# Moving the loading and preparation of the weights into a radix sort of the edge lists

**Trace summary.** One profiled execution on the slowest core, in us unless ns is written; L12 is line 12 of the kernel. 1 busy time (PEld: TensorE's weight loads), 2 busy tenths in 40 slices (PEclk: granted clock), 3 DMA queues, 4 the chain that ended last, 5 costly groups with the idle time before them and its releaser, 6 DMA issues. The chain is left out here.

```text
span 6685.8 us, 99821 instructions
## 1 busy us (share of the span) xinstructions
PE 4417.7 (66%) x20833; PEld 3171.4 (47%) x20833; DVE 4422.3 (66%) x12127; ACT 2636.3 (39%) x6493; POOL 4703.4 (70%) x4787
## 2 busy tenths in 40 slices
PE   4777555398998999989989989100008890005998
PEld 2322111277886767767767767100007770004666
DVE  6766555677888875558867766455436666666776
ACT  0333222255664223332235555344433332333555
POOL 0777677376777877778877757677677776776664
PEclk9766555599998999999999999555559995557999
DMA  1000100267996549984589976788778984557998
GB/s 19 2 2 2 12 2 2 64 202 233 308 308 201 144 148 305 313 280 142 144 308 398 393 248 202 258 306 305 216 206 284 309 301 140 155 156 263 368 354 290
DMA packets 559142, 1385.89 MB, mean 207 GB/s; under 512 B 162837, under 2 KB 321234, under 8 KB 559042
## 3 DMA queue, kind: packets, MB, share of 16 engines
q0 software_dynamic: 206240, 498.61, 25.9%
q1 hardware_dynamic: 296066, 578.31, 25.6%
q10 hardware_dynamic: 56736, 308.03, 11.4%
HBM read 913.84 MB, written 470.69 MB: 207 GB/s over the span
## 5 line engine op out<-in xcount | busy, mean ns | idle before, releaser
L1115 POOL DMA_INDIRECT in_n<-seg_d,ends_d x1955 | 1901.3, 973 | 678.8 <-issue 572.8
L1171 ACT COPY xT_n<-ps_n 128x512 f32<-128x512 f32 x975 | 509.1, 594 | 1366.2 <-PE ps_n L1132 1366.2
L1145 PE MATMUL ps_n<-w_g,xT_n 128*128 128x256 f32 x3128 | 767.9, 396 | 50.9 <-DVE u_n L1255 50.2
L1184 ACT ACTIVATE u_n<-u_n,scale_n 128x256 f32<-128x256 f32 x1564 | 796.5, 595 | 1.4 <-ACT u_n L1184 1.4
L1145 PE MATMUL ps_n<-w_root,xT_n 128*128 128x256 f32 x3128 | 758.6, 393 | 48.9 <-DVE u_n L1274 48.9
L1145 PEld LDWEIGHTS ps_n<-w_g,xT_n 128*128 128x128 f32 x3128 | 588.4, 195 | 181.6 <-issue 97.0
L1145 PEld LDWEIGHTS ps_n<-w_root,xT_n 128*128 128x128 f32 x3128 | 582.3, 193 | 175.4 <-issue 93.9
L1274 DVE TENSOR_TENSOR u_n<-ps_n,in_n 128x512 f32<-128x512 f32 x588 | 402.2, 684 | 380.2 <-DMA in_n<-seg_d,ends_d 248.4
L614 POOL DMA_INDIRECT sorted_lo<-outrec_lo,to_lo x400 | 388.7, 972 | 222.0 <-ACT to_lo L550 200.1
L1132 PE MATMUL ps_n<-ident,in_n 128*128 128x128 f32 x3910 | 487.1, 275 | 84.0 <-DVE in_n L1235 44.5
L994 PE MATMUL ps_e<-acc_e,carry_d 128*128 128x260 f32 x8 | 3.3, 503 | 785.6 <-DVE acc_e L914 784.9
(11 more groups left out here) (366 smaller groups left out, 9872.0 us busy)
## 6 DMA issues: line engine op xcount, KB each, us to landing
in_n<-x SPq DMA_DIRECT2D x195, 768.0 KB
in_n<-x SPq DMA_DIRECT2D x130, 780.0 KB
x<-u_n ACTq DMA_DIRECT2D x130, 768.0 KB
y<-u_n ACTq DMA_DIRECT2D x130, 768.0 KB
in_n<-y SPq DMA_DIRECT2D x130, 768.0 KB
seg_d<-acc_e SPq DMA_DIRECT2D x600, 130.0 KB
seg_d<-res_e SPq DMA_DIRECT2D x400, 130.0 KB, 3.0
x<-u_n ACTq DMA_DIRECT2D x65, 780.0 KB
```

Source lines behind the costliest of these rows:

```text
L1115: pool.indirect_dma_start(out=inp[s][0][0:pp, q, :], out_offset=None, in_=ins[0][0][:, :], in_offset=bass.IndirectOffsetOnAxis(ap=o.ends[0 ...
L1145: last = pe.matmul(out_ps[0:pp, g, q * D:(q + 1) * D], xT[:, s % 2, g, z:z + pp], matrix[:, c, :], start=(bias is None and c == 0), stop=( ...
L1171: last = act.copy(xT[:, s % 2, g, 0:m * D], turn_ps[:, g, 0:m * D])
L1184: last = act.activation(u[s][0:pp, q, 0:D], u[s][0:pp, q, 0:D], ACT.Identity, bias=scale[0:pp, s, q, 1:2], scale=scale[0:pp, s, q, 0:1])
```

**Starting point.**

- time, median of 3: 6693.01 us (6691.95 to 6695.97)
- profiled execution, its own time: 6687.54 us
- its span: 6685.8 us
- mean granted TensorE clock: 0.806
- TensorE busy: 4417.7 us (66%)
- VectorE busy: 4422.3 us (66%)
- ScalarE busy: 2636.3 us (39%)
- GpSimd busy: 4703.4 us (70%)
- HBM read, written: 913.84 MB, 470.69 MB

**Reference program.**

```python
# layer 0: mean over neighbours
out = relu(agg @ W_l.T + b_l + x @ W_r.T) + h
# layer 1: twice; h is a mean over the edges of relation r, W[r] is block-diagonal (64 blocks of 4x4)
out = x @ root + bias
for r in range(16):
    out = out + einsum('nbi,bio->nbo', h[r].reshape(N, 64, 4), W[r]).reshape(N, d)
# layer 2
h = x @ W + b
# layer 3: graph convolution, then attention
xw = x @ W2
e = leaky_relu((xw @ a_src)[src] + (xw @ a_dst)[dst], 0.2)
```

**Change tried.** The tiles for the raw weights move to a scope that lasts until the end of the second sort pass. The load instructions leave the first block and are issued in the "lo" pass, on the same queue, behind the loads of the edge lists. The arithmetic leaves the first block too: the loop over 50 rounds of the "hi" pass becomes 13 loops of four rounds (the last of two) on VectorE and TensorE, and between two loops stands one piece of it. ScalarE and GpSimd keep one loop over 50 rounds. The first block keeps GpSimd's constants and VectorE's eight small operations on `sel`.

```diff
-                dve.wait_ge(load[0].sem, load[0].base)
-
-                link(dve, dve.tensor_scalar(w_raw[:, :, :, :], w_raw[:, :, :, :], 0.5, None, ALU.mult))
...
-                link(dve, dve.tensor_copy(vb[:, :], bc[:, 1, 0:D]))
...
+                        load_weights(sp)
...
+                splits = [(0, ROUNDS)]
+                tp = None
                 if digit:
+                    splits = [(a, min(a + 4, ROUNDS)) for a in range(0, ROUNDS, 4)]
+                    tp = tmp.enter_context(nc.psum_tensor("tp", [P, 2, 512], F32))
...
+                    for part_no, (a, b) in enumerate(splits):
+                        with dve.Fori(a, b) as i:
...
+                        if digit:
+                            weights_on_vector(dve, part_no, tp)
...
+                    for part_no, (a, b) in enumerate(splits):
+                        with pe.Fori(a, b) as i:
...
+                        if digit:
+                            weights_on_tensor(pe, part_no, tp)
```

More of the change, by code:

```diff
@@ L175, in link @@
             eng.wait_ge(chain.sem, chain.base)
-        with ExitStack() as tmp:
[L179 to L196, removed]
-            block = tmp.enter_context(nc.Block(no_gpsimd_drain=True))
[L199 to L229, removed]
@@ new lines, in gnn_kernel @@
+        LISTS = 2
+        base_hi = sb("base_hi", [P, LISTS, D])
+        end_row = sb("end_row", [P, LISTS * 2, 256], I32)
+        wt = ctx.enter_context(ExitStack())
+        w_raw = sb("w_raw", [P, 2, C2, D], F32, wt)
+        att_col = sb("att_col", [P, 2, C2], F32, wt)
+        att_bc = sb("att_bc", [P, 2, C2, P], F32, wt)
+        w2t = sb("w2t", [P, C2, D], F32, wt)
+        rel_raw = sb("rel_raw", [96, 2, 1024], F32, wt)
+        rel_hi = sb("rel_hi", [96, 2, 1024], BF16, wt)
+        rel_mid = sb("rel_mid", [96, 2, 1024], BF16, wt)
@@ new lines, in gnn_kernel, with load_weights @@
+        rel_lo = sb("rel_lo", [96, 2, 1024], BF16, wt)
+        b_raw = sb("b_raw", [3, 2, D], F32, wt)
+        b_part = sb("b_part", [3, 3, 2, D], BF16, wt)
+        sel = sb("sel", [P, 6], F32, wt)
+        names = ("bias2", "b2")
+        b_dram = (A["L1_gnn_bias2"], A["L3_gnn_b2"])
+        plain = {"root1": "L1_gnn_root1", "root2": "L1_gnn_root2", "l2": "L2_gnn_W",
+                 "g1": "L3_gnn_W1", "g2": "L3_gnn_W2"}
+        w_load, rel_load = load[2], load[3]
+        def load_weights(sp):
+            loads = 0
+            for i, n in enumerate(("L0_gnn_W_l", "L0_gnn_W_r")):
+                sp.dma_start(w_raw[:, i], A[n].rearrange("(c p) n -> p c n", p=P)).then_inc(w_load.sem, 16)
+                loads += 1
+            for n, src in plain.items():
+                sp.dma_start(mats[n][:, :, :], A[src].rearrange("(c p) n -> p c n", p=P)).then_inc(w_load.sem, 16)
+                loads += 1
+            for i, n in enumerate(("L3_gnn_att_src", "L3_gnn_att_dst")):
+                for c in range(C2):
+                    sp.dma_start(att_col[:, i, c:c + 1], A[n][c * P:(c + 1) * P].rearrange("(p a) -> p a", a=1)).then_inc(w_load.sem, 16)
+                    loads += 1
+            sp.dma_start(b_l0[:, 0:D], A["L0_gnn_b_l"].rearrange("(a d) -> a d", a=1).broadcast_to([P, D])).then_inc(w_load.sem, 16)
+            sp.dma_start(b_l1[:, :], A["L1_gnn_bias1"].rearrange("(a d) -> a d", a=1).broadcast_to([P, D])).then_inc(w_load.sem, 16)
+            sp.dma_start(b_l2[:, :], A["L2_gnn_b"].rearrange("(a d) -> a d", a=1).broadcast_to([P, D])).then_inc(w_load.sem, 16)
+            sp.dma_start(b_g1[:, :], A["L3_gnn_b1"].rearrange("(a d) -> a d", a=1).broadcast_to([P, D])).then_inc(w_load.sem, 16)
+            loads += 4
+            for i in range(2):
+                for k in range(3):
+                    sp.dma_start(b_raw[k:k + 1, i, :], b_dram[i].rearrange("(a d) -> a d", a=1)).then_inc(w_load.sem, 16)
+                    loads += 1
+            for i, n in enumerate(("L1_gnn_W1", "L1_gnn_W2")):
+                for k in range(3):
+                    for j in range(4):
+                        sp.dma_start(rel_raw[32 * k:32 * k + RELS, i, j * D:(j + 1) * D].rearrange("r (b o) -> r b o", o=4),
+                                     A[n].rearrange("r b i o -> i r b o")[j]).then_inc(rel_load.sem, 16)
+            w_load.close(16 * loads)
+            rel_load.close(16 * 24)
@@ new lines, in gnn_kernel @@
+        w_marks = {}
+        def weights_on_vector(dve, part_no, tp):
+            if part_no == 0:
+                dve.wait_ge(w_load.sem, w_load.base)
+                link(dve, dve.tensor_scalar(w_raw[:, :, :, :], w_raw[:, :, :, :], 0.5, None, ALU.mult))
+                link(dve, dve.tensor_scalar(b_l0[:, 0:D], b_l0[:, 0:D], 0.5, None, ALU.mult))
+                for i in range(2):
+                    for c in range(C2):
+                        link(dve, dve.tensor_scalar(att_bc[:, i, c, :], ones[:, :], att_col[:, i, c:c + 1], None, ALU.mult))
+            if part_no == 1:
+                dve.wait_ge(pe_step.sem, pe_step.at(2))
+                for c in range(C2):
+                    link(dve, dve.tensor_copy(mats["wl"][:, c, :], tp[:, c, 0:D]))
+            if part_no == 2:
+                dve.wait_ge(pe_step.sem, pe_step.at(3))
+                for c in range(C2):
+                    link(dve, dve.tensor_copy(mats["wr"][:, c, :], tp[:, c, 0:D]))
+            if part_no == 3:
+                dve.wait_ge(pe_step.sem, pe_step.at(4))
+                for c in range(C2):
+                    link(dve, dve.tensor_copy(w2t[:, c, :], tp[:, c, 0:D]))
+            if part_no == 4:
+                dve.wait_ge(pe_step.sem, pe_step.at(5))
+                link(dve, dve.tensor_copy(va[:, :], tp[:, 0, D:2 * D]))
+                link(dve, dve.tensor_copy(vb[:, :], tp[:, 1, D:2 * D]))
+            if part_no == 5:
+                link(dve, dve.tensor_copy(b_part[:, 0], b_raw[:, :, :]))
+                link(dve, dve.tensor_tensor(b_raw[:, :, :], b_raw[:, :, :], b_part[:, 0], ALU.subtract))
+                link(dve, dve.tensor_copy(b_part[:, 1], b_raw[:, :, :]))
+                link(dve, dve.tensor_tensor(b_raw[:, :, :], b_raw[:, :, :], b_part[:, 1], ALU.subtract))
+                link(dve, dve.tensor_copy(b_part[:, 2], b_raw[:, :, :]))
+            if part_no == 6:
+                for i, n in enumerate(names):
+                    o = bias3[n][:, 0:D]
+                    link(dve, dve.tensor_scalar(o, b_part[:, 0, i, :], sel[0:3, 0:1], None, ALU.mult))
+                    for k in (1, 2):
+                        link(dve, dve.scalar_tensor_tensor(o, b_part[:, k, i, :], sel[0:3, k:k + 1], o, ALU.mult, ALU.add))
+                    link(dve, dve.tensor_copy(bias3[n][:, D:2 * D], o))
+            if part_no == 7:
+                dve.wait_ge(rel_load.sem, rel_load.base)
+                link(dve, dve.tensor_copy(rel_hi[:, :, :], rel_raw[:, :, :]))
+                link(dve, dve.tensor_tensor(rel_raw[:, :, :], rel_raw[:, :, :], rel_hi[:, :, :], ALU.subtract))
+            if part_no == 8:
+                link(dve, dve.tensor_copy(rel_mid[:, :, :], rel_raw[:, :, :]))
+                link(dve, dve.tensor_tensor(rel_raw[:, :, :], rel_raw[:, :, :], rel_mid[:, :, :], ALU.subtract))
+            if part_no == 9:
+                link(dve, dve.tensor_copy(rel_lo[:, :, :], rel_raw[:, :, :]))
+            if part_no in (10, 11):
+                i = part_no - 10
+                o = rel_w[i][:, :]
+                link(dve, dve.tensor_scalar(o, rel_hi[:, i, :], sel[0:96, 3:4], None, ALU.mult))
+                for k, part_k in ((1, rel_mid), (2, rel_lo)):
+                    link(dve, dve.scalar_tensor_tensor(o, part_k[:, i, :], sel[0:96, 3 + k:4 + k], o, ALU.mult, ALU.add))
+            w_marks[part_no] = chain.base
@@ new lines, in weights_on_tensor @@
+        def weights_on_tensor(pe, part_no, tp):
+            if part_no > 3:
+                return
+            pe.wait_ge(chain.sem, w_marks[part_no])
+            if part_no < 3:
+                for j in range(C2):
+                    for c in range(C2):
+                        of = mats["g2"] if part_no == 2 else w_raw[:, part_no]
+                        ins = pe.transpose(tp[:, c, j * P:(j + 1) * P], of[:, j, c * P:(c + 1) * P], ident[:, :])
+            else:
+                for i in range(2):
+                    for c in range(C2):
+                        ins = pe.matmul(tp[:, i, D:2 * D], att_bc[:, i, c, :], w2t[:, c, :], start=(c == 0), stop=(c == C2 - 1))
+            ins.then_inc(pe_step.sem, 1)
@@ L261, in _ @@
                     link(dve, dve.tensor_tensor(sel[:, 3 + k:4 + k], sel[:, 3 + k:4 + k], sel[:, 4 + k:5 + k], ALU.subtract))
-                dve.wait_ge(load[0].sem, load[0].base)
-                link(dve, dve.tensor_scalar(w_raw[:, :, :, :], w_raw[:, :, :, :], 0.5, None, ALU.mult))
[L265 to L300, removed]
-                link(dve, dve.tensor_copy(vb[:, :], bc[:, 1, 0:D]))
[L303 to L315, removed]
-                    ins.then_inc(pe_step.sem, 1)
```

(72 more changed lines are left out.)

**Predicted.** The prediction took the first block to lie wholly on the path and the ring of scattered stores to set the second sort pass. It summed 6693.0 - 56.9 + 2 = 6638 us, range 6628 to 6652 us.

**After the run.** Run time went down by 0.8%.

The changed kernel takes 6634.53 us (median of 6, 6629.04 to 6651.75), the kernel before 6694.49 us (median of 6, 6690.4 to 6699.56). The ratio is 0.992, with a 95% interval of 0.9909 to 0.9931: 46 to 61 us faster. The profiled executions have spans of 6685.8 us and 6632.4 us, a difference of 53.4 us.

The account below looks back on a forecast made before the run.

Parts of the forecast that it names:

- The first step: First block: everything from VectorE's last constant (7.28 us) to the last copy (64.16 us) lies on the path; removing it saves 56.9 us.
- The second: First sort pass: loads issued behind the edge lists have the counting phase and the whole pass to land.
- The third: Second sort pass: pieces of at most 3.5 us vanish in VectorE's lead; 2 us charged for the whole.
- The size of the lead: Second sort pass: with eight slots VectorE runs about seven stores, 8.9 us, ahead.
- paced by the ring: Second sort pass: the ring of scattered stores sets the pass, at 1.27 us a store, issue plus idle.
- the charge of 2 us for the second pass: Second sort pass: 2 us added for leaving and entering 12 more loops on VectorE and TensorE, pieces included.
- The last: Stages after the sort: edge passes and node passes should stay as they are.
- The sum: Whole kernel: 6693.0 - 56.9 + 2 = 6638 us.
- The way to slower: Second sort pass: all 12 seams drain the ring, some 6 us each, losing 72 us, near 6708 us; slower had chance 0.03.

**Why the prediction was right.**

The main cause of the measured outcome is that the sort no longer waits for the weights: the kernel's first block had 32 us until the last load had landed and 25 us of arithmetic behind that on the path, and now the second block begins at 7.90 us instead of 64.79 us. With the loads alone put back it began at 39.40 us and the kernel took 6667.9 us, against 6686.9 us for the kernel before on the same chip; the kernel with the whole change, measured at another time, took 6634.5 us.

The arithmetic now stands in the second sort pass, in twelve seams: places where VectorE leaves one loop over rounds and enters the next. A pass is 400 scattered stores, which GpSimd issues through a ring of eight slots.

- The first step said that everything between VectorE's last constant (7.28 us) and the end of the block (64.16 us) lies on the path and that 56.9 us go away. It held to a tenth of a us: 64.79 - 7.90 = 56.9 us.
- The second said that the loads, issued behind the edge lists, have the first sort pass to land in. It held: VectorE waited 5.01 us for the edge lists, and 4.79 us before, and the first pass grew no longer.
- The third said that the pieces vanish in the second pass, because VectorE runs ahead there and the pieces are short, and charged 2 us for seams and pieces together. For the pauses it held: without the arithmetic on the relation weights, but with all twelve seams and the other pieces, the pass took 505.1 us, no more than the 505.8 us before. A seam had been guessed at a microsecond or two; VectorE's idle behind each of the twelve was 0.32 or 0.33 us. The size of the lead was wrong. It was put at seven stores or 8.9 us; with all pieces in one seam GpSimd went on for 18.6 us, because ScalarE in turn runs ahead of GpSimd, which the step left out. And the stores were said to be paced by the ring. The pace of 1.27 us was right, but the idle ahead of a store never passed 0.31 us, before or after the change: GpSimd's own issues set the pass, and the ring had slack.
- The term that was mis-sized is the charge of 2 us for the second pass: the measured one is 7.6 us. The step looked for what a pause of VectorE does to the ring and not for what a running VectorE instruction does to GpSimd. Seven store issues lasted 1.7 to 2.7 us instead of 0.96 us because a long CAST, TENSOR_TENSOR or SCALAR_TENSOR_TENSOR on the relation weights was running, and 7.5 us of issue time in a pass bound by GpSimd's issues is 7.5 us of pass. With the same arithmetic in instructions of 256 elements instead of 1024 and 2048 the pass fell from 513.3 to 506.7 us, and without that arithmetic to 505.1 us.
- The last said that the later stages stay as they are. From the end of the sort they took 5480.6 us after 5481.0 us. That the two agree so closely is luck in part: over the six traces of the changed kernel, the one before and four variants this stretch varied between 5473.8 and 5496.5 us.
- The sum landed within 4 us of the median partly by luck: the missing 5.6 us in the second pass met 3.1 us that the first pass gained (510.2 to 507.1 us). That gain, too, is time of GpSimd's issues, 388.7 us in sum before and 385.5 us after, but its cause is open. In the kernel before 52 of the 400 issues of that pass lasted 1.01 us or more (mostly 1.04 to 1.06 us, one store in eight), after it 8 or 9; no run here tells why. All four variants, too, had this pass at 507 to 509 us. The spans of the two traces differ by 53.4 us and the medians by 60.0 us, so a forecast of 55 us can't be judged to the microsecond.
- The way to slower, every seam draining the ring, did not happen. At the seams the idle ahead of a store stayed at 0.3 us.

In the traces a store's issue that was running when the CAST of 1.22 us began ended 0.12 us behind the CAST's end, though it had begun 0.42 us ahead of it. An issue that began inside the TENSOR_TENSOR ended 0.83 us behind its end, and one that began inside a SCALAR_TENSOR_TENSOR also 0.83 us behind its end. The Trainium skill, "SBUF — State Buffer", section "SBUF: two separate sides", says that VectorE and GpSimd share a pair of SBUF ports as a lock, and that a copy in one of VectorE's two-port modes keeps GpSimd from writing the descriptors of a DMA; under "A bandwidth-pool intuition that's wrong" it has the block last until the copy's end plus about 115 ns. The 0.12 us of the trace agree. That the CAST ran in such a mode is argued only from its pace, 2048 elements in 1.22 us where the TENSOR_TENSOR took 2.29 us. The same section says that an instruction with two SBUF inputs stands only against a GpSimd instruction that reads SBUF. The store takes its indices from an SBUF tile (`to_hi`), and the 0.83 us fit a read at its start. That the index read is what waits was not tested alone. What the runs show is that long instructions on these weights hold the store up and that short ones hardly do.

**What to carry to other kernels.**

Preparation that the first stages do not need should not stand ahead of them: put its loads behind those that are needed at once, and its arithmetic into a later stage that is bound by something else. Before placing arithmetic into a stage, ask for two things: how far the engine runs ahead there (follow the ring through every engine up to the bound one, not only the next), and whether its instructions share a resource with the bound engine. Where GpSimd issues DMAs and bounds the stage, cut VectorE's long SBUF instructions into short ones: more total VectorE time was the cheaper choice here (6.2 us instead of 3.5 us in one piece, and a pass shorter by 6.6 us).

**What the runs showed of the hardware.**

- A GpSimd indirect store issue of 0.96 us became 1.75 us beside a VectorE CAST of 1.22 us, and 2.73 us when it began inside a TENSOR_TENSOR of 2.29 us with two SBUF inputs. Beside pieces of 256 elements it stayed at 1.12 us or less.
- A long instruction does not hold an issue in every position. Two SCALAR_TENSOR_TENSOR of 1.28 us ran back to back, 1071.59 to 1072.87 us and 1072.90 to 1074.18 us. The issue that began at 1071.97 us lasted 1.72 us and ended at 1073.69 us, inside the second one, 0.83 us behind the end of the first. Behind the TENSOR_TENSOR it was the same 0.83 us. So both seem to hold an issue at its start and not at its end.
- It happens away from the weights, too. In three of the four variants the last store of the first pass began inside a TENSOR_TENSOR of 1.22 or 1.23 us that works on counters (`upto`) and not on weights, and lasted 1.74 us.
- The idle of GpSimd between two such issues was 0.30 to 0.31 us whatever the profile named as its releaser.
- Twelve extra exits and entries of loops on VectorE and TensorE cost nothing measurable in a pass that another engine bounds (505.1 us with them, 505.8 us without); VectorE's idle behind each was 0.32 or 0.33 us.
